# Graph attention block: left and right projections in mixed halves, the triangle products as one full and two quarter products, another order and earlier loads

## The chip, the core and the metric

The kernel runs on one core of a Trainium2 chip. The metric is the time of one execution on the device in microseconds (us). The engines named below are TensorE (PE in the profile, its weight loads PEld), VectorE (DVE), ScalarE (ACT), GpSimd (POOL) and SyncE (SP), which here only issues DMAs.

## What is computed

64 items, each with 128 rows of 384 features `x` and a 128 x 128 adjacency matrix `adj`. Cut to what matters:

```python
h = relu(layernorm(x))
for l in range(2):                        # graph layers
    a = softmax(h @ h.T / sqrt(384))
    attn = a * adj / (sum(a * adj) + 1e-10)
    hl, hs, hr = h @ Wl.T + bl, h @ Ws.T + bs, h @ Wr.T + br
    ctx = (attn * upper) @ hl + diag(attn) * hs + (attn * lower) @ hr
    h = relu(layernorm(ctx) * g + beta)
x = x + h
h = relu(layernorm(x))
q, k, v = h @ Wq + bq, h @ Wk + bk, h @ Wv + bv    # 12 heads of 32
x = x + softmax(mask(q @ k.T / sqrt(32) + b * adj)) @ v
```

`upper` holds the positions j > i, `lower` those with j < i. So row i of the context takes the left projection of the rows after it and the right projection of those before it.

## The kernel before

Each engine has one instruction stream, written out by hand as a function `step`, which is called for t = 0 to 69. In step t the parts under `on[k]` work on item t - k: seven stages of a software pipeline. Parts of different items stand in one step in the order in which the text has them, and that order is the order on the engine, with semaphores between engines. Two copies of each buffer alternate; the eight PSUM banks are given to the parts by hand.

Per item, TensorE does, for each of the two graph layers, three transposes of the rows (`transpose_rows`, or of `o_rows`), the similarity `h @ h.T` (`similarity`), three row projections of 384 columns (`project_rows`, names `LEFT`, `RIGHT`, `SELF`), the transpose of `delta` (the masked exp) and the context. Then come `project_columns` for Q and K, `project_rows` for V, `scores_of`, the transposes of the probabilities (`transpose_probs`), `apply_probs` and `transpose_out`. Float32 operands are split by hand into a high and a low fp16 part, so that a projection is nine matmuls: three row blocks by three pairs of parts. The context, the transposes and `apply_probs` run in float32; a float32 product leaves two records in the trace.

Small tiles of the array are in use in two places. `scores_of` issues groups of four matmuls that read 32 partitions each and write four banks, all 128 partitions. `apply_probs` issues groups of four that read 128 partitions and write 32 partitions each of one bank. All else uses the full 128 x 128 array.

The context is two float32 products over all 128 rows into one bank, `delta` transposed having been multiplied with both triangles (`tri`, by `mask_deltaT`):

```python
nc.tensor.matmul(dst[:, 0:D], dT[:, 0, :], prj[:, LEFT, :], start=True, stop=False)
nc.tensor.matmul(dst[:, 0:D], dT[:, 1, :], prj[:, RIGHT, :], start=False, stop=True)
```

ScalarE copies projections out of PSUM, does the exps and makes the high parts; VectorE makes the low parts, masks, norms and adds the biases of the right projection; GpSimd adds the biases of the left one and does the small arithmetic of the norms. At the start, weights are split into high and low parts by ScalarE (`w_hi`) and VectorE (`w_lo`), layer by layer. SyncE issues all loads in one queue: x of item 0, then in step 0 all nine weights and the constants, and behind them the adjacency and the x of item 1.

Of the kernel before, what the change touches and what calls it, by code (L numbers as in the profile page):

```python
# [21 lines left out]
LEFT, SELF, RIGHT = range(3)  # L22
QW, KW, VW = 6, 7, 8
SPLIT_ORDER = (LEFT, RIGHT, SELF, 3 + LEFT, 3 + RIGHT, 3 + SELF, QW, KW, VW)
HI, LO = 0, 1
STAGES = 7
FILL = 8
# [3 lines left out]
def graph_block_program(nc: bass.Bass, x, adj, wl, bl, ws, bs, wr, br, ln_w, ln_b,  # L31
                        wq, bq, wk, bk, wv, bv, beta, out):

# [21 lines left out]
    tri = sb("tri", [128, 2, 128])  # L55
# [50 lines left out]
    memsets_made, fills_made = sem("memsets_made"), sem("fills_made")  # L106
# [26 lines left out]
    def counts(eng, t, u, ks):  # L133
        if isinstance(t, int):
            return {k: min(max(t + 1 - k, 0), ITEMS) for k in ks}
        return {k: eng.to_reg(t + (u + 1 - k)) if u + 1 != k else t for k in ks}

    def dma_counts(eng, t, u, ks):
        if isinstance(t, int):
            return {k: 16 * max((t - k) // 2 + 1, 0) for k in ks}  # L140
        return {k: eng.to_reg(t * 8 + 16 * ((u - k) // 2 + 1)) for k in ks}

    def is_step(t, n):
        return isinstance(t, int) and t == n

    def slots(u):
        return [(u - k) % 2 for k in range(STAGES)]

    def run_steps(eng, step):
        for t in range(ITEMS + STAGES - 1):  # L150
            step(t, t, [0 <= t - k < ITEMS for k in range(STAGES)])
# [5 lines left out]
    def _(sp):  # L157
        w_src = [wl[0], ws[0], wr[0], wl[1], ws[1], wr[1], wq, wk, wv]

        def load_weights(first, end):  # L160
            for i in range(first, end):
                n = SPLIT_ORDER[i]
                sp.dma_start(w_raw[i], w_src[n].rearrange("(k p) n -> p k n", p=128)).then_inc(w_loaded[n], 16)

        def load_graph_constants(l):
            for m, b in ((LEFT, bl), (RIGHT, br), (SELF, bs)):
                sp.dma_start(bias3[:, l, m, :], row(b, l)).then_inc(graph_consts_loaded[l], 16)
# [12 lines left out]

        def rows_of(a, item):
            return a[bass.ds(item, 1)].rearrange("o s d -> (o s) d")

        def item_of(t, u, k):
            return t - k if isinstance(t, int) else t + (u - k)

        def step(t, u, on):
            n, p = counts(sp, t, u, (2, 3, 4, 6)), slots(u)
            if on[0]:
# [32 lines left out]
    def _(pe):  # L222
# [61 lines left out]
        def step(t, u, on):  # L284
# [26 lines left out]
            if on[1]:  # L311
                if is_step(t, 1):
                    pe.wait_ge(w_lo_made, SPLIT_ORDER.index(LEFT) + 1)
# [543 lines left out]
```

## Time and profile before

| | before |
|---|---|
| median of 3 runs | 1463.26 us (1462.0 to 1463.94) |
| profiled execution | 1464.12 us |
| its span, first to last instruction | 1462.4 us |
| TensorE busy | 1400.5 us, 96% |
| VectorE busy | 1221.3 us, 84% |
| ScalarE busy | 789.0 us, 54% |
| GpSimd busy | 720.5 us, 49% |
| mean granted TensorE clock | 0.991 of 2.4 GHz |
| DMA | 60.36 MB, 13% of the 16 engines' time |

Busy time is the union of the records of an engine. Matmuls are pipelined, so that a record of TensorE is longer than what it adds to the stream: the distance from one start to the next tells that. The profile's summary gives totals; the table of stretches shows in which of them an engine is busy all the time, and the timeline shows the single places.

### The profile page before, as it was taken

The numbers are of one execution on the slowest core, as the hardware profiler recorded it, in microseconds if no ns is written. First come the engines' busy times: TensorE is split into PE (matmuls) and PEld (weight loads), VectorE is DVE, ScalarE is ACT, GpSimd is POOL, SyncE is SP. The second block draws the span as 40 slices with busy tenths as digits, with TensorE's granted clock in tenths as the row PEclk, the third lists the DMA queues.
The fourth block names the chain that finished last, engine by engine and source line by source line (L and its number), as shares of the span: only waits on it lengthen the run. The fifth ranks groups of instructions, "written<-read, shape, count | busy, mean of one in ns | idle before, by whom it ended". The sixth has DMA issues, their size and how long they took to land. (4 is left out here: it accounts for less than half of the span.)

```text
span 1462.4 us, 39503 instructions
## 1 busy us (share of the span) xinstructions
PE 1400.5 (96%) x14656; PEld 996.6 (68%) x14656; DVE 1221.3 (84%) x4681; ACT 789.0 (54%) x2957; POOL 720.5 (49%) x1291
## 2 busy tenths in 40 slices
PE   0699999999999999999999999999999999999996
PEld 0467677677777767767767767777776776776774
DVE  1688888888888888888888888888888888888884
ACT  1346456546546545655645655654654554565564
POOL 2444544544554555454454454454455455445442
PEclk9899999999999999999999999999999999999998
DMA  7111111111111111111111111111111111111000
GB/s 237 33 27 30 45 38 30 45 38 30 45 37 37 39 43 38 31 45 38 30 45 37 31 45 37 31 45 37 31 44 38 38 37 45 37 31 45 23 13 23
DMA packets 61617, 60.36 MB, mean 41 GB/s; under 512 B 7408, under 2 KB 61424, under 8 KB 61424
## 3 DMA queue, kind: packets, MB, share of 16 engines
q1 hardware_dynamic: 61424, 57.83, 13.1%
q8 instruction: 115, 1.88, 0.5%
q14 instruction: 78, 0.64, 0.2%
HBM read 45.22 MB, written 12.58 MB: 40 GB/s over the span
## 5 line engine op out<-in xcount | busy, mean ns | idle before, releaser
L231 PE MATMUL bank<-w_hi,hT_hi 128*128 128x384 f16 x1344 | 439.7, 327 | 0.0
L231 PE MATMUL bank<-w_lo,hT_hi 128*128 128x384 f16 x1344 | 439.5, 327 | 0.0
L231 PE MATMUL bank<-w_hi,hT_lo 128*128 128x384 f16 x1344 | 439.5, 327 | 0.0
L412 ACT ACTIVATE probs<-scores,s_nbias 128x128 f32<-128x128 f32 x768 | 296.6, 395 | 0.0
L804 POOL TENSOR_TENSOR proj<-proj,bias 128x384 f32<-128x384 f32 x64 | 63.7, 996 | 413.7 <-ACT proj L430 413.7
L437 ACT ACTIVATE proj<-bank 128x384 f32<-128x384 f32 x64 | 31.4, 491 | 359.9 <-PE bank L231 359.9
L240 PE MATMUL bank<-hT_hi,w_hi 128*128 128x128 f16 x1152 | 202.3, 221 | 3.6 <-DVE hT_lo L521 3.6
L240 PE MATMUL bank<-hT_lo,w_hi 128*128 128x128 f16 x1152 | 202.3, 221 | 0.0
L240 PE MATMUL bank<-hT_hi,w_lo 128*128 128x128 f16 x1152 | 202.3, 221 | 0.0
L231 PEld LDWEIGHTS bank<-w_lo,hT_hi 128*128 128x128 f16 x1344 | 132.0, 98 | 96.4 <-issue 29.1
L231 PEld LDWEIGHTS bank<-w_hi,hT_hi 128*128 128x128 f16 x1344 | 135.7, 101 | 84.9 <-issue 1.0
L231 PEld LDWEIGHTS bank<-w_hi,hT_lo 128*128 128x128 f16 x1344 | 131.9, 98 | 87.7 <-issue 1.4
L544 DVE CUSTOM_DVE_ANT_0 scores<-bank,adj_bias 128x128 f32<-128x128 f32 x768 | 178.3, 280 | 0.7 <-PE bank L263 0.7
L521 DVE SCALAR_TENSOR_TENSOR hT_lo<-bank,hT_hi 128x384 f16<-128x384 f32 x192 | 107.0, 557 | 66.1 <-ACT hT_hi L467 29.1
L412 ACT ACTIVATION_READ_ACCUMULATOR probs<-scores,s_nbias 128x1 f32 x768 | 149.4, 195 | 0.0
L269 PE MATMUL bank<-ident,probs 128*128 128x128 f32 x768 | 119.6, 278 | 3.0 <-ACT v_rows L461 1.1
L439 ACT ACTIVATE proj<-bank 128x384 f32<-128x384 f32 x64 | 31.5, 493 | 163.4 <-PE bank L231 163.4
L240 PEld LDWEIGHTS bank<-hT_hi,w_hi 128*128 128x128 f16 x1152 | 113.8, 99 | 3.9 <-DVE w_lo L517 3.8
L240 PEld LDWEIGHTS bank<-hT_lo,w_hi 128*128 128x128 f16 x1152 | 113.7, 99 | 1.5
L240 PEld LDWEIGHTS bank<-hT_hi,w_lo 128*128 128x128 f16 x1152 | 113.7, 99 | 0.0
L255 PE MATMUL bank<-proj,deltaT 128*128 128x384 f32 x256 | 103.6, 486 | 0.0
L256 PE MATMUL bank<-proj,deltaT 128*128 128x384 f32 x256 | 103.5, 486 | 0.0
(120 smaller groups left out, 3389.4 us busy)
## 6 DMA issues: line engine op xcount, KB each, us to landing
x_in<-in_x SPq DMA_DIRECT2D x128, 192.0 KB, 2.5
adj_in<-in_adj SPq DMA_DIRECT2D x192, 64.0 KB, 2.3
out<-y_out SPq DMA_DIRECT2D x64, 192.0 KB, 1.9
w_room<-in_L_gnn_Wl SPq DMA_DIRECT2D x1, 576.0 KB, 4.8
w_room<-in_L_gnn_Wr SPq DMA_DIRECT2D x1, 576.0 KB, 6.2
w_room<-in_L_gnn_Ws SPq DMA_DIRECT2D x1, 576.0 KB, 7.2
scores<-in_L_gnn_Wl SPq DMA_DIRECT2D x1, 576.0 KB, 10.5
scores<-in_L_gnn_Wr SPq DMA_DIRECT2D x1, 576.0 KB, 11.5
```

The costliest lines, as they stand in the source:

```text
L231: last = nc.tensor.matmul(dst[:, 0:D], h[a][:, k, :], w_part[b][:, n, k, :], start=(k == 0 and (a, b) == (HI, HI)), stop=(k == KT - 1 and ...
L240: last = nc.tensor.matmul(dst[:, m * S:(m + 1) * S], w_part[a][:, n, k, m * 128:(m + 1) * 128], h[b][:, k, :], start=(k == 0 and (a, b) == ...
L255: nc.tensor.matmul(dst[:, 0:D], dT[:, 0, :], prj[:, LEFT, :], start=True, stop=False)
L256: nc.tensor.matmul(dst[:, 0:D], dT[:, 1, :], prj[:, RIGHT, :], start=False, stop=True).then_inc(done, 1)
L269: last = nc.tensor.transpose(dst[:, k * S:(k + 1) * S], probs[s][:, r, k, :], ident[:, :])
L412: last = nc.scalar.activation(probs[s][:, r, k, :], scores[s][:, r, k, :], ACT.Exp, bias=s_nbias[s][:, r, k:k + 1], scale=A_SCALE, accum_o ...
L437: nc.scalar.activation(proj[0][p[2]][:, LEFT, :], bank[1][:, 0:D], ACT.Copy).then_inc(proj_copied[0][LEFT], 1)
L439: nc.scalar.activation(proj[0][p[2]][:, SELF, :], bank[1][:, 0:D], ACT.Copy).then_inc(proj_copied[0][SELF], 1)
L521: nc.vector.scalar_tensor_tensor(h[LO][:, :, :], tiles(b), 0.0, h[HI][:, :, :], ALU.max, ALU.subtract).then_inc(made, 1)
L544: last = nc.vector.tensor_tensor_reduce(out=scores[s][:, r, k, :], in0=b[:, k * S:(k + 1) * S], in1=adj_bias[s][:, :], scale=1.0, scalar=- ...
L804: nc.gpsimd.tensor_tensor(proj[1][p[2]][:, LEFT, :], proj[1][p[2]][:, LEFT, :], bias3[:, 1, LEFT, :], ALU.add).then_inc(proj_biased[1][LEF ...
```

## The change

1. The left and right projections are made half and half. `MIX` holds, in rows 0 to 63, the right projection and in rows 64 to 127 the left one; `REST` the other way round. `project_halves` issues nine pairs of matmuls, each pair one half of the output partitions with one weight matrix and the other half with the other.
2. `context` is one full product of `MIX` with a mask `TRI_MIX` (for source rows 0 to 63 the lower triangle, for 64 to 127 the upper), plus two products of 64 x 64 for `REST`: source rows and target rows both 0 to 63, or both 64 to 127. Outside these two blocks the `REST` mask is zero.
3. The two masks are put together from `above_below` by four VectorE copies at the start; the biases are loaded in halves (eight loads per layer instead of five).
4. The loads: x of items 0 and 1 and their adjacency first, then the attention constants, the constants of layer 1, the weights of layer 2, its constants, the attention weights. The first three weights are issued from ScalarE's queue. ScalarE and VectorE do the high and low parts of the first h ahead of the weight splits.
5. Nine stages instead of seven, and another order and bank assignment in every `step`; waits that the order implies are left out where all stages are on.

```diff
+        def project_halves(dst, h, first, last_, done):
+            for k in range(KT):
+                for a, b in ((HI, HI), (HI, LO), (LO, HI)):
+                    for half, n in ((slice(0, HALF), first), (slice(HALF, S), last_)):
+                        last = nc.tensor.matmul(dst[half, 0:D], h[a][:, k, half], w_part[b][:, n, k, :],
+                                                start=(k == 0 and (a, b) == (HI, HI)),
+                                                stop=(k == KT - 1 and (a, b) == (LO, HI)))
+            last.then_inc(done, 1)
...
         def context(dst, dT, prj, done):
-            nc.tensor.matmul(dst[:, 0:D], dT[:, 0, :], prj[:, LEFT, :], start=True, stop=False)
-            nc.tensor.matmul(dst[:, 0:D], dT[:, 1, :], prj[:, RIGHT, :], start=False, stop=True).then_inc(done, 1)
+            nc.tensor.matmul(dst[:, 0:D], dT[:, TRI_MIX, :], prj[:, MIX, :], start=True, stop=False)
+            for half in (slice(0, HALF), slice(HALF, S)):
+                last = nc.tensor.matmul(dst[half, 0:D], dT[half, TRI_REST, half], prj[half, REST, :], start=False, stop=True)
+            last.then_inc(done, 1)
...
+            if is_step(t, 0):
+                for i in range(2):
+                    sp.dma_start(x_in[0][i][:, :], rows_of(x, i)).then_inc(x_loaded[0][i], 16)
+                for i in range(2):
+                    for j in (0, 2):
+                        sp.dma_start(adj_in[j][i][:, :], rows_of(adj, i)).then_inc(adj_loaded[j][i], 16)
+                load_attention_constants()
+                load_graph_constants(0)
+                load_weights(sp, 3, 6)
+                load_graph_constants(1)
+                load_weights(sp, 6, 9)
...
+            if on[5]:
+                pe.wait_ge(hT_lo_made[1], n[5])
+                similarity(bank[0], hT[1][p[5]], u_done[1])
+                pe.wait_ge(att_made, n[8])
+                project_halves(bank[5], hT[1][p[5]], 3 + RIGHT, 3 + LEFT, proj_done[1][MIX])
...
+        load_weights(act, 0, 3)
+        run_steps(act, step)
```

TensorE in the steady part, before: the context of the second graph layer with the last projection matmul ahead of it and the first ones of the next projection. `deltaT` is the masked, transposed delta, `hT` the transposed rows.

```order
L231 MATMUL bank<-w_hi,hT_1_lo 128x384
L255 MATMUL bank<-proj_1,deltaT_1 128x384
L256 MATMUL bank<-proj_1,deltaT_1 128x384
L231 MATMUL bank<-w_hi,hT_0_hi 128x384
L231 MATMUL bank<-w_lo,hT_0_hi 128x384
L231 MATMUL bank<-w_hi,hT_0_lo 128x384
```

The same place afterwards; `x2` is a pair of matmuls.

```order
L235 MATMUL bank<-w_hi,hT_1_lo 128x384
L269 MATMUL bank<-proj_1,deltaT_1 128x384
L271 MATMUL bank<-proj_1,deltaT_1 64x384 x2
L244 MATMUL bank<-w_hi,hT_0_hi 64x384 x2
L244 MATMUL bank<-w_lo,hT_0_hi 64x384 x2
L244 MATMUL bank<-w_hi,hT_0_lo 64x384 x2
```

The second full product has become a pair of quarters, and a projection in halves follows it without a full matmul between.

TensorE around the product with the probabilities (`probsT` with `v_rows`, tiles of 32 columns), before:

```order
L231 MATMUL bank<-w_hi,hT_0_lo 128x384
L225 MATMUL bank<-ident,h_rows_1 128x128 x3
L275 MATMUL bank<-probsT,v_rows 32x128 x8
L225 MATMUL bank<-ident,h_rows_1 128x128 x3
L275 MATMUL bank<-probsT,v_rows 32x128 x4
L269 MATMUL bank<-ident,probs 128x128 x3
```

And afterwards:

```order
L229 MATMUL bank<-ident,h_rows_1 128x128 x3
L269 MATMUL bank<-proj_0,deltaT_0 128x384
L271 MATMUL bank<-proj_0,deltaT_0 64x384 x2
L291 MATMUL bank<-probsT,v_rows 32x128 x8
L285 MATMUL bank<-ident,probs 128x128 x3
L291 MATMUL bank<-probsT,v_rows 32x128 x4
L235 MATMUL bank<-w_hi,hT_0_hi 128x384
```

The quarters of the first layer's context now stand directly ahead of the 32-column tiles, and the V projection behind them.

SyncE's queue at the start, afterwards (before, the nine weights and all constants stand between the two x loads):

```order
L192 DMA x_in_0<-in_x 128x384
L192 DMA x_in_1<-in_x 128x384
L195 DMA adj_in_0<-in_adj 128x128 x2
L195 DMA adj_in_1<-in_adj 128x128 x2
L173 DMA bv_rows<-in_L_gnn_bv 128x384
L175 DMA bqk<-in_L_gnn_bq 128x3x1
L176 DMA bqk<-in_L_gnn_bk 128x3x1
L177 DMA beta_col<-in_L_gnn_beta 128x1
L167 DMA bias<-in_L_gnn_br 64x384
```

The x of item 1 has moved to the front, and the attention constants from the end to ahead of the first biases.

## Rows read from the trace of the kernel before

**Rows 1.** Table of stretches: length, then busy us (instructions) by engine, clock, DMA.
```profile
30.80:80.00 49.20, 32.46 (x207) 21.50 (x208) 33.46 (x70) 14.87 (x30) 22.28 (x32) 0.83 0.13 36
...
120.00:1400.00 1280.00, 1280.00 (x13515) 913.28 (x13513) 1114.96 (x4307) 714.24 (x2714) 655.08 (x1178) 1.00 0.13 38
1400.00:1462.40 62.40, 48.42 (x547) 34.37 (x544) 36.83 (x161) 33.02 (x127) 19.24 (x30) 0.93 0.05 17
```

**Rows 2.** Timeline of TensorE, one period: start, us, engine, line, operation, out<-in, count.
```profile
700.82 0.49 PE L225 MATMUL bank<-ident,h_rows 128*128 128x128 f32 x3
701.24 0.65 PE L275 MATMUL bank<-probsT,v_rows 128*32 128x128 f32 x16
701.82 0.55 PE L225 MATMUL bank<-ident,h_rows 128*128 128x128 f32 x3
702.29 0.43 PE L275 MATMUL bank<-probsT,v_rows 128*32 128x128 f32 x8
702.65 0.55 PE L269 MATMUL bank<-ident,probs 128*128 128x128 f32 x3
703.03 0.22 PE L249 MATMUL bank<-hT_hi 128*128 128x128 f16 x1
...
722.51 0.49 PE L225 MATMUL bank<-ident,h_rows 128*128 128x128 f32 x3
```

**Rows 3.** Table of stretches: PE, PEld, DVE, ACT, POOL in that period.
```profile
700.82:722.51 21.69, 21.69 (x230) 15.48 (x229) 18.96 (x75) 12.06 (x47) 11.18 (x21) 1.00 0.13 38
```

**Rows 4.** Timeline of TensorE, transposes between full matmuls.
```profile
705.38 0.49 PE L225 MATMUL bank<-ident,o_rows 128*128 128x128 f32 x3
705.71 0.22 PE L240 MATMUL bank<-hT_hi,w_hi 128*128 128x128 f16 x1
```

**Rows 5.** Timeline of TensorE, into and out of the scores.
```profile
710.82 0.33 PE L231 MATMUL bank<-w_hi,hT_lo 128*128 128x384 f16 x1
711.07 0.23 PE L263 MATMUL bank<-kT_hi,qT_hi 32*128 32x128 f16 x4
...
711.53 0.22 PE L263 MATMUL bank<-kT_hi,qT_lo 32*128 32x128 f16 x4
711.68 0.33 PE L303 MATMUL bank<-ident,delta 128*128 128x128 f32 x1
711.85 0.33 PE L231 MATMUL bank<-w_hi,hT_hi 128*128 128x384 f16 x1
```

**Rows 6.** Timeline of TensorE, a context and the projection behind it.
```profile
713.32 0.81 PE L255 MATMUL bank<-proj,deltaT 128*128 128x384 f32 x2
713.96 0.81 PE L256 MATMUL bank<-proj,deltaT 128*128 128x384 f32 x2
714.61 0.33 PE L231 MATMUL bank<-w_hi,hT_hi 128*128 128x384 f16 x1
714.77 0.33 PE L231 MATMUL bank<-w_lo,hT_hi 128*128 128x384 f16 x1
```

**Rows 7.** Timeline of the head; in brackets idle time before, and what ended it.
```profile
15.36 1.16 ACT L399 ACTIVATE bias<-bias 128x1152 f32<-128x1152 f32 x1 [4.77 <-DMA shift<-in_L_gnn_ln_b]
18.15 1.40 SPq L172 DMA_DIRECT2D bv_rows<-in_L_gnn_bv  x1
24.54 0.44 SPq L210 DMA_DIRECT2D adj_in<-in_adj  x1
29.85 0.56 DVE L559 BATCH_NORM_STATS2 stats<-x_in 128x6 f32<-128x384 f32 x1 [25.68 <-DMA x_in<-in_x]
30.89 0.87 PE L225 MATMUL bank<-ident,h_rows 128*128 128x128 f32 x3 [30.89 <-DVE h_rows L573]
37.40 0.29 DVE L525 CUSTOM_DVE_ANT_0 delta<-e_rows,adj_in 128x128 f32<-128x128 f32 x1
44.09 0.49 PE L225 MATMUL bank<-ident,h_rows 128*128 128x128 f32 x3
54.59 0.52 PE L231 MATMUL bank<-w_hi,hT_hi 128*128 128x384 f16 x1
```

## What the change will do to the time

> **What bounds the kernel now.** The first view to read is the table of stretches [rows 1]. From 120 to 1400 us the matmul engine is busy for all of 1280 us; only the ramp at the start and the one at the end hold idle time. So the next view is the timeline of that engine over one period. The three transposes of h_rows at 700.82 come again at 722.51 [rows 2], so an item costs 21.69 us, and 64 items are 1388.2 of the 1462.4 us span. The other 74.2 us are the two ramps. In the same period the vector engine is busy for 18.96 us [rows 3], ScalarE and GpSimd for 12 us or less. They decide nothing while the matmul engine never waits. Hence two questions: does the change shorten or lengthen what TensorE issues per item, and what does it do to the ramps?
>
> "Busy" hides one thing. A matmul's record is longer than its share of the stream, so the time from one start to the next has to be read. Three fp32 transposes take 0.33 us from start to start [rows 4], 0.11 each. Around the small tiles this does not hold. The sixteen 32-column records at 701.24 last 0.58 us until the next start, the eight at 702.29 last 0.36 [rows 2]. The difference, eight records in 0.22 us, says that four tiles go through together in 0.11 us; and 0.14 us of each stretch is no work but the way out of the tiles. Over the whole place, 700.82 to 703.03, 2.21 us hold 9 transposes (0.99) and 6 passes of four tiles (0.66): 0.56 us are lost at four changes of tile shape, 0.14 each. At the scores [rows 5] 710.82 to 711.85 is 1.03 us, of which one projection matmul is 0.16, nine groups of four 32-row tiles 0.52 (eight of them start within 0.46) and a transpose 0.11: 0.24 lost at two changes, 0.12 each.
>
> **The change part by part.**
>
> *Projections in halves.* Four of the seven row projections of an item (left and right, both layers) become 9 pairs of 64-column matmuls over the same 384 moving columns. One after the other, a pair would cost two starts of 0.16 us (714.61 to 714.77 [rows 6]) instead of one: 9 x 0.16 x 4 = 5.8 us per item. Together, it costs one. The nearest row is the one of the 32-column tiles, each with its own moving data, of which four run in the time of one [rows 2]; I take no cost. A gain is excluded, since the columns streamed are the same.
>
> *Context.* Now two full fp32 products, 713.32 to 713.96 and on to 714.61 [rows 6], 0.645 us each. Afterwards one full product and two quarters of 64 rows by 64 columns, each still with 384 moving columns. In sequence the quarters cost 1.29 us, together 0.645, and the latter would leave the context where it is. Less than that, half of 0.645, would need the price to fall with the rows used. The nearest row speaks against it: the 32-row tiles of the scores take 0.0575 us a group of 128 columns [rows 5], what full matmuls of that width take. I take 0.645: no gain in the very place that the edit names.
>
> The Trainium skill speaks against the change here. "TensorEngine Tiling (Array Packing)", Restrictions and Gotchas, says that different row tiles cannot access the same PSUM bank simultaneously; the two quarters are different row tiles and add into one bank. The scores' row tiles each write a bank of their own, so no row here tests it. By this rule the sum would be that of the rival on quarters in sequence.
>
> *Changes of tile shape.* This is the term that decides. Before, an item has six: into and out of the scores, twice into and out of the 32-column tiles. Afterwards, by the order of the engine's instructions, there are twelve: into MIX and REST of the second layer, out to the delta transpose, into the scores, out, from the full product to the quarters, from them to MIX of the first layer, out of REST, again to the quarters, from them to the 32-column tiles, out, in, out. Six more at 0.12 to 0.14 us. I take 0.12, since the new ones mostly lead to matmuls of 384 columns, behind which the next weight load has room. 6 x 0.12 = 0.72 us per item, 46 us over 64 items. Ends: 0.09 (the way in alone: 700.82 to 701.24 less three transposes) gives 35 us, 0.14 gives 54.
>
> *New order on the other engines.* Their work is the same but for four small copies at the start. Biases, copies and statistics keep their counts. VectorE has 21.69 - 18.96 = 2.7 us to spare per item, 3.4 in the longer period. TensorE waits for nothing in the period now, so no wait can be won back. What can be lost is a rival below.
>
> *Early loads.* In the head, VectorE waits 25.68 us for the x of item 1 [rows 7], whose load is queued behind 23 weight and constant loads. The h_rows of item 0 stand behind that wait on VectorE, so TensorE starts at 30.89. The change puts two x and four adjacency loads first and issues the first three weights from ScalarE's queue. The new head: x of item 0 is read at 3.4 us as now, transposes by 6 to 7, first similarity near 8, the first three low parts by 12. The next gate is ScalarE, whose scale of the first biases now stands ahead of the first exp. Those biases were ready for it at 15.36 us. Now they are issued behind the attention constants, which take 24.54 - 18.15 = 6.4 us to issue, and as eight loads rather than five: about 14.6 us when the last is issued, and 17 to 24 when it has landed. I take 19, so the first delta comes near 21 us, against 37.40. Behind it stand the self projection (nine matmuls, at half clock twice 0.16 us each, an estimate), a few transposes and the context (1.3): its end is near 25.6. From the end of the first context, where the transposes at 44.09 start, to the first projection of layer 2 at 54.59 it was 10.5 us. Of that some 1.5 go, because the low part of h now stands ahead of the weight splits. First projection of layer 2: about 34.6 instead of 54.6, so 20 us won; 12 to 26 with the ends of the landing. The later ramp has its stall for the attention weights before and after, and TensorE works in five of the stages in both, so I leave the 16.7 us idle of 30.8 to 80 (less its share in the 20) and the 14 us at the end as they are.
>
> **Sum**, against the profiled execution's own 1464.12 us: + 46 - 20 = 1490; that execution lies 0.9 us above the median, so 1489.
>
> **Rivals.**
>
> *Quarters in sequence.* Both contexts take 0.645 us more: 2 x 0.645 x 64 = 83 us, 1572. For it: two row tiles add into one bank, which the kernel never did. Against it: they write separate partitions.
>
> *Cheap changes of shape: faster.* It ends on the other side where a change costs less than 20 / (6 x 64) = 0.052 us. The mechanism would be that from one tile shape to another (quarters to halves, quarters to 32 columns) nothing drains, and that at the new places, in front of 384-column matmuls, the weight load which is exposed at the transposes is hidden. At 0 the time is 1443, at 0.02 it is 1451. Against it: 0.09 us stands even at the way in, where only a small load follows. Quarters at half price would give 1489 - 41 = 1448, much the same.
>
> *VectorE late in the new order.* At the end of a step TensorE's last halves wait for the normalised output to leave its bank, behind ScalarE's copies and VectorE's low parts. If an item waits half of a 0.56 us VectorE operation such as the statistics [rows 7] there, 64 x 0.3 = 19 us: 1508.
>
> *Early loads that bring nothing.* If the first biases or the weights of layer 2 land near 36 us, the head stays: 1509.
>
> *Halves in sequence.* 5.8 x 64 = 374 us: above 1800.
>
> **How the numbers follow.** Forecast 50%, its own range 1473 to 1505 by the two prices' ends. Cheap changes 20%, VectorE late 9%, quarters in sequence 8%, no gain in the head 7%, halves in sequence 3%, something I have not seen 3%. A measurement here can tell 0.2%, 3 us, from no change. A range of 1444 to 1512 takes in the forecast, most of the faster case, VectorE's and the head's, and leaves out the two sequences. Faster by over 0.2%: 21%; within: 6%, where head and changes of shape cancel; slower: 73%.
>
> **What would show it.** A period near 22.4 us, read between two equal places of TensorE's timeline, and no idle time within. 64-column records in pairs, nine pairs in 1.5 us. The quarter records, from the first one to the first projection behind, in 0.65 us plus the changes; 1.3 means sequence, 0.3 the half price. About 0.1 us without a start at each of the twelve places. First transposes before 8 us, first projection of layer 2 near 35. I would be wrong in the sum's first term if the period stayed at 21.7, and in the second if the first projection of layer 2 stayed past 45.

## The result and the profile after

| | before | after |
|---|---|---|
| median | 1463.6 us (1462.0 to 1463.95, 4 runs) | 1505.09 us (1504.64 to 1506.63, 4 runs) |
| profiled execution, its span | 1464.12, 1462.4 us | 1504.64, 1502.9 us |
| time per item (TensorE) | 21.69 us | 22.43 us |
| the two ramps: span less 64 items | 74.2 us | 67.4 us |
| mean granted TensorE clock | 0.991 | 0.984 |

The change makes the kernel slower: after / before is 1.0285, 95% interval 1.0273 to 1.0297, which is 41.5 us. The forecast was 1489 us, 26 us slower, with a range of 1444 to 1512. Direction and range held. The two terms did not hold equally well: 64 x (22.43 - 21.69) = 47.4 us were added in the period, where 46 had been forecast; the ramps gave back 6.8 us, where 20 had been forecast.

The page of after gives the totals, in its first part:

```profile
span 1502.9 us, 44583 instructions
PE 1451.5 (97%) x17216; PEld 994.6 (66%) x17216; DVE 1207.8 (80%) x4685; ACT 798.5 (53%) x2957; POOL 707.8 (47%) x1291
```

The table of stretches of after answers to [rows 1] and [rows 3]. Columns: from:to, length, busy us (instructions) of PE, PEld, DVE, ACT, POOL, granted clock, DMA share, GB/s:

```profile
120.00:1400.00 1280.00, 1280.00 (x15355) 880.70 (x15353) 1067.77 (x4168) 699.63 (x2626) 626.69 (x1140) 1.00 0.12 37
20.00:40.00 20.00, 6.13 (x19) 2.91 (x19) 2.58 (x10) 1.82 (x5) 2.45 (x4) 0.52 0.63 177
708.16:730.59 22.43, 22.43 (x271) 15.44 (x271) 18.69 (x74) 12.26 (x46) 10.95 (x21) 1.00 0.12 37
```

As before, TensorE is busy for all 1280 us of the middle, and in one period the other engines are busy for about as long as they were (VectorE 18.69 us against 18.96, ScalarE 12.26 against 12.06, GpSimd 10.95 against 11.18). The period grew on TensorE. The second row shows the head: from 20 to 40 us TensorE works for 6.13 us, at a granted clock of 0.52 (about the lower level, 1.2 GHz).

The timeline of TensorE in after answers to [rows 2] and [rows 6]. Columns: start, us, engine, line, operation, out<-in, shape, count. The first and the last row are the same place of two neighbouring items:

```profile
708.16 0.81 PE L269 MATMUL bank<-proj,deltaT 128*128 128x384 f32 x2
708.90 0.86 PE L271 MATMUL bank<-proj,deltaT 64*64 64x384 f32 x4
709.69 0.35 PE L244 MATMUL bank<-w_hi,hT_hi 128*64 128x384 f16 x2
...
712.48 0.33 PE L244 MATMUL bank<-w_hi,hT_lo 128*64 128x384 f16 x2
712.74 0.55 PE L285 MATMUL bank<-ident,probs 128*128 128x128 f32 x3
...
730.59 0.81 PE L269 MATMUL bank<-proj,deltaT 128*128 128x384 f32 x2
```

Three things are to be seen. From 709.69 to 712.48 start 17 pairs of halves: 2.79 / 17 = 0.164 us a pair, so the two halves of a pair run at the same time. From 708.16 to 709.69 are 1.53 us, which hold the full product, both quarters and two changes of tile shape. If the full product takes 0.645 us (as in [rows 6]) and the two quarters together also 0.645, then 0.24 is left for two changes, 0.12 each. This place alone can't tell a quarter's price from that of a change; the runs below can. Quarters in sequence would need 1.94 us without any change. And from the last pair to the transposes are 0.26 us, of which the pair itself is 0.16: 0.10 for a change.

The timeline of all engines in the head of after answers to [rows 7]. In brackets: idle time before the instruction, and what ended it. SPq is the queue in which SyncE issues loads:

```profile
6.80 0.88 PE L229 MATMUL bank<-ident,h_rows 128*128 128x128 f32 x3 [6.80 <-DVE h_rows L726]
...
18.04 1.16 ACT L418 ACTIVATE bias<-bias 128x1152 f32<-128x1152 f32 x1 [6.68 <-DMA shift<-in_L_gnn_ln_b]
21.04 2.45 SPq L209 DMA_DIRECT2D x_in<-in_x  x1
32.37 0.56 DVE L714 BATCH_NORM_STATS2 stats<-x_in 128x6 f32<-128x384 f32 x1 [18.99 <-DMA x_in<-in_x]
...
33.51 0.29 DVE L541 CUSTOM_DVE_ANT_0 delta<-e_rows,adj_in 128x128 f32<-128x128 f32 x1
33.87 0.47 PE L339 MATMUL bank<-ident,delta 128*128 128x128 f32 x1 [17.11 <-DVE delta_sum L541]
...
48.98 0.53 PE L244 MATMUL bank<-w_hi,hT_hi 128*64 128x384 f16 x2 [1.97 <-DVE w_lo L533]
```

TensorE starts at 6.80 us instead of 30.89. The first biases are scaled at 18.04, near the 19 taken. But the first delta, which was to follow at 21, comes at 33.51. VectorE has the statistics of the next item's x in front of it and waits 18.99 us for that x. This x is that of item 2. The change put the x of items 0 and 1 ahead of the weights; the third x is issued at 21.04 us, behind the loads that stand before it in SyncE's queue, and is there at 32.37. That is 11.3 us from issue to use, where the page gives 2.5 us as the median of all x loads from issue to landing: the DMA engines are busy for 63% of the stretch from 20 to 40 us. It is the wait of [rows 7] (25.68 us, for the x of item 1), one item later. The first projection of layer 2 then starts at 48.98 us instead of 54.59.

### The profile page after: what moved, and what is told of

The parts are those of the page before. It is cut to its first block and busy times, and to the rows that moved or that the text cites. A ratio compares the mean times of both kernels' runs of the same rounds, so it can differ in the third digit from the quotient of the medians.

```text
span 1502.9 us, 44583 instructions
## 1 busy us (share of the span) xinstructions
PE 1451.5 (97%) x17216; PEld 994.6 (66%) x17216; DVE 1207.8 (80%) x4685; ACT 798.5 (53%) x2957; POOL 707.8 (47%) x1291
## 5 line engine op out<-in xcount | busy, mean ns | idle before, releaser
L823 POOL TENSOR_TENSOR proj<-proj,bias 128x384 f32<-128x384 f32 x64 | 63.7, 996 | 446.6 <-ACT proj L440 446.6
L244 PE MATMUL bank<-w_hi,hT_hi 128*64 128x384 f16 x1536 | 257.6, 332 | 4.0 <-DVE w_lo L533 4.0
L244 PE MATMUL bank<-w_lo,hT_hi 128*64 128x384 f16 x1536 | 254.4, 328 | 0.0
L244 PE MATMUL bank<-w_hi,hT_lo 128*64 128x384 f16 x1536 | 254.3, 328 | 0.0
L443 ACT ACTIVATE proj<-bank 128x384 f32<-128x384 f32 x64 | 31.4, 491 | 405.0 <-PE bank L244 405.0
L235 PE MATMUL bank<-w_hi,hT_hi 128*128 128x384 f16 x576 | 190.1, 330 | 0.4 <-DVE ctx L675 0.4
L235 PE MATMUL bank<-w_lo,hT_hi 128*128 128x384 f16 x576 | 188.8, 328 | 0.0
L235 PE MATMUL bank<-w_hi,hT_lo 128*128 128x384 f16 x576 | 188.6, 327 | 0.0
L244 PEld LDWEIGHTS bank<-w_hi,hT_hi 128*64 128x64 f16 x1536 | 87.0, 110 | 80.9 <-issue 37.7
L244 PEld LDWEIGHTS bank<-w_hi,hT_lo 128*64 128x64 f16 x1536 | 87.6, 111 | 38.5
L793 POOL TENSOR_TENSOR proj<-proj,bias 128x384 f32<-128x384 f32 x64 | 65.1, 1017 | 101.0 <-ACT proj L456 101.0
```

The lines of the kernel that those rows point to most:

```text
L235: last = nc.tensor.matmul(dst[:, 0:D], h[a][:, k, :], w_part[b][:, n, k, :], start=(k == 0 and (a, b) == (HI, HI)), stop=(k == KT - 1 and ...
L244: last = nc.tensor.matmul(dst[half, 0:D], h[a][:, k, half], w_part[b][:, n, k, :], start=(k == 0 and (a, b) == (HI, HI)), stop=(k == KT - ...
L443: nc.scalar.activation(proj[0][p[4]][:, MIX, :], bank[2][:, 0:D], ACT.Copy).then_inc(proj_copied[0][MIX], 1)
L793: nc.gpsimd.tensor_tensor(proj[0][p[3]][:, SELF, :], proj[0][p[3]][:, SELF, :], bias3[:, 0, SELF, :], ALU.add).then_inc(proj_biased[0][SEL ...
L823: nc.gpsimd.tensor_tensor(proj[1][p[3]][:, MIX, :], proj[1][p[3]][:, MIX, :], bias3[:, 1, MIX, :], ALU.add).then_inc(proj_biased[1][MIX], 1)
```

## Experiments

Theory: the loss is TensorE's changes of tile shape, at about 0.12 us each; the gain in the head is small because of the x of item 2. Rival: the new order, by a wait in some loop through the other engines, lengthens the period. A period is the distance between two equal rows of TensorE one item apart. Each ratio is against runs of before that were made together with the run; their medians were 1463.60 us for after, 1463.89 for full_context, full_all, x2_early and before_x12, 1463.75 for before_halves, before_tiles, before_merged and before_head, and 1464.38 for the other three.

### Undoing the tiles in the new order

**full_context** keeps everything of after, but makes the second triangle product with the full array. Two changes of shape fewer per item; the halves stay.

```diff
-            for half in (slice(0, HALF), slice(HALF, S)):
-                last = nc.tensor.matmul(dst[half, 0:D], dT[half, TRI_REST, half], prj[half, REST, :], start=False, stop=True)
-            last.then_inc(done, 1)
+            nc.tensor.matmul(dst[:, 0:D], dT[:, TRI_REST, :], prj[:, REST, :], start=False, stop=True).then_inc(done, 1)
```

> The changed kernel with both context products over the full array again (the REST mask is zero outside the two blocks, so the result stays); the projections stay in halves. This takes away two changes of tile shape per item: from the full product to the quarters, twice, while the way from the quarters to what follows stays as a way into other tiles. Theory (quarters run together and cost what a full product costs, changes cost about 0.12 us each): period 22.43 - 0.2 to 0.3 = 22.1 to 22.2 us, time 1505 - 13 to 19, about 1489. Rival, quarters in sequence: period down by 1.3 us, time near 1422. Rival, a pair of quarters is cheaper than a full product: period up, by 0.4 us if it takes half, time near 1530.

**full_all** also makes the projections whole again (left in MIX's place, right in REST's, with masks to match), with the new order and loads kept. Six changes fewer.

```diff
-            for m, first, last in ((MIX, br, bl), (REST, bl, br), (SELF, bs, bs)):
+            for m, first, last in ((MIX, bl, bl), (REST, br, br), (SELF, bs, bs)):
...
-                    for half, n in ((slice(0, HALF), first), (slice(HALF, S), last_)):
-                        last = nc.tensor.matmul(dst[half, 0:D], h[a][:, k, half], w_part[b][:, n, k, :],
+                    for n in (last_,):
+                        last = nc.tensor.matmul(dst[:, 0:D], h[a][:, k, :], w_part[b][:, n, k, :],
```

> The changed kernel with full projections and full context products, so with six changes of tile shape per item as before, but with its new order, banks and loads. Theory (the loss is in the changes of tile shape alone): period back to 21.69 us, time 1505 - 64 x 0.74 = 1457 to 1458. Rival, the new order itself makes TensorE lose time: period above 21.9 us, time above 1470. If the halves themselves cost something beyond the changes of shape, the period falls by more than the six changes at 0.12 us explain, below 21.6.

| | changes of shape per item | period | median | ratio to before, 95% |
|---|---|---|---|---|
| after | 12 | 22.43 us | 1505.09 us | 1.0285 (1.0273 to 1.0297) |
| full_context | 10 | 22.20 us | 1489.79 us | 1.0175 (1.016 to 1.019) |
| full_all | 6 | 22.51 us | 1505.83 us | 1.0287 (1.0269 to 1.0304) |

full_context gains 15.3 us, 0.12 us per change and item, as expected. So a full product costs what a pair of quarters costs, to within the uncertainty of a change's price: at half price for the quarters, the period would have grown by some 0.4 us. full_all misses its expectation of 1457: it gives all of the gain back, which the theory excludes. The stretch from 120 to 1400 us, of full_context and then of full_all, same columns as above:

```profile
120.00:1400.00 1280.00, 1280.00 (x15265) 905.00 (x15262) 1079.10 (x4217) 705.20 (x2648) 680.69 (x1157) 1.00 0.13 38
```

```profile
120.00:1400.00 1280.00, 1261.49 (x13008) 872.16 (x13006) 1100.00 (x4156) 707.63 (x2622) 655.67 (x1137) 1.00 0.12 37
```

Two equal places one item apart in full_context:

```profile
707.67 0.55 PE L229 MATMUL bank<-ident,h_rows 128*128 128x128 f32 x3
...
729.87 0.55 PE L229 MATMUL bank<-ident,h_rows 128*128 128x128 f32 x3
```

In full_all TensorE is no longer busy throughout: 18.5 us are idle, and as a record is longer than its share of the stream, more than that is lost. The timeline shows one place, and what VectorE and GpSimd do around it (rows between those shown are left out, here and in the next view):

```profile
710.62 0.61 DVE L633 SCALAR_TENSOR_TENSOR scaled<-ctx,mean_var,gain 128x384 f32<-128x384 f32 x1
...
711.79 0.22 DVE L640 RECIPROCAL p_recip<-p_sum 128x12 f32<-128x12 f32 x1
711.93 0.36 DVE L548 TENSOR_TENSOR deltaT<-bank,tri 128x256 f32<-128x256 f32 x1
712.20 0.55 DVE L646 TENSOR_TENSOR proj<-bank,bias 128x384 f32<-128x384 f32 x1
712.22 0.33 PE L235 MATMUL bank<-w_hi,hT_lo 128*128 128x384 f16 x1
712.81 0.55 PE L229 MATMUL bank<-ident,h_rows 128*128 128x128 f32 x3 [0.26 <-DVE proj L646]
713.15 1.00 POOL L791 TENSOR_TENSOR proj<-proj,bias 128x384 f32<-128x384 f32 x1 [0.99 <-ACT proj L454]
713.19 0.99 DVE L656 TENSOR_SCALAR s_nbias<-s_max 128x3 f32<-128x3 f32 x1
```

The transposes at 712.81 need the bank that VectorE's bias addition at 712.20 reads. From 712.22 to 712.81 pass 0.59 us, where such a matmul takes 0.16: 0.43 us are lost. VectorE was not idle before it: the scaling, the masked scores of four heads and two smaller operations stand there back to back. Two more places in the same period wait for VectorE:

```profile
718.89 0.62 DVE L695 SCALAR_TENSOR_TENSOR o_rows<-scaled,rstd,shift 128x384 f32<-128x384 f32 x1 [0.79 <-POOL rstd L807]
719.32 0.22 PE L262 MATMUL bank<-hT_hi,hT_lo 128*128 128x128 f16 x1
719.43 0.55 DVE L535 SCALAR_TENSOR_TENSOR hT_lo<-bank,hT_hi 128x384 f16<-128x384 f32 x1
719.57 0.55 PE L229 MATMUL bank<-ident,o_rows 128*128 128x128 f32 x3
720.04 0.23 PE L253 MATMUL bank<-hT_hi,w_hi 128*128 128x128 f16 x1
```

0.25 us from 719.32 to 719.57 where a matmul takes 0.055, and 0.47 to 720.04 where three transposes take 0.33, are 0.19 and 0.14 lost. The three places make 0.76 us, nearly all of the 0.82 us by which the period exceeds before's 21.69.

Is this a floor of the new order? full_context says no: in the same order and with the same loads it keeps a period of 22.20 us with TensorE busy for all 1280 us. With less work for TensorE, full_all is slower than that. What differs most on VectorE is one small operation of the attention stage, L656. All its instances in the middle, with the shortest, median and longest time in ns, in full_context and then in full_all:

```profile
L656 DVE TENSOR_SCALAR s_nbias<-s_max x58: 159/161/167, 130.8 to 1396.4; 128x3 f32<-128x3 f32 x58
```

```profile
L656 DVE TENSOR_SCALAR s_nbias<-s_max x57: 166/992/998, 128.0 to 1388.1; 128x3 f32<-128x3 f32 x57
```

In full_all it starts at 713.19, just behind the start of GpSimd's bias addition at 713.15, and ends with it at about 714.2. In full_context the same operation is done at 708.22, before that addition starts at 708.43. So the operation takes 0.83 us more per item where it falls behind GpSimd's, and VectorE is what TensorE waits for. That this is the cause of the longer period is argued from the rows and not shown: no run moved either of the two. What the two runs do show is that the order as such holds nothing back at 22.20 us, so that nothing points to a part of it in after's 22.43. To see what the tiles cost with nothing else changed, they have to be put into before's order.

### The tiles alone, in before's order

**before_halves** is before with its projections of left and right in mixed halves, the masks and the halved bias loads that go with them, and both products full. Five more changes of shape. **before_tiles** has the quarters too, eight more.

```diff
-                project_rows(bank[4], hT[1][p[2]], 3 + LEFT, proj_done[1][LEFT])
+                project_halves(bank[4], hT[1][p[2]], 3 + RIGHT, 3 + LEFT, proj_done[1][LEFT])
...
-                project_rows(bank[2], hT[1][p[2]], 3 + RIGHT, proj_done[1][RIGHT])
+                project_halves(bank[2], hT[1][p[2]], 3 + LEFT, 3 + RIGHT, proj_done[1][RIGHT])
```

and in before_tiles alone:

```diff
-            nc.tensor.matmul(dst[:, 0:D], dT[:, 1, :], prj[:, RIGHT, :], start=False, stop=True).then_inc(done, 1)
+            for half in (slice(0, HALF), slice(HALF, S)):
+                last = nc.tensor.matmul(dst[half, 0:D], dT[half, 1, half], prj[half, RIGHT, :], start=False, stop=True)
```

> The kernel before, in its own order, with the left and right projections in mixed halves and the masks and bias loads that go with them; both context products stay full, the result stays. Its TensorE order then has 11 changes of tile shape per item instead of 6 (into the halves ahead of the scores, and into, out, into, out around the delta transpose of the first layer). Theory (a change costs about 0.12 us, the halves nothing): period 21.69 + 5 x 0.12 = 22.3 us, time 1464 + 38 = 1502. If the changes cost nothing by themselves and the longer period of the changed kernel is due to its order alone: 1464. If halves cost in themselves: above 1510.

> As the one with halves, and the second context product as two quarters: the whole change of the tiles in the order of the kernel before, 14 changes of tile shape per item. Theory: period 21.69 + 8 x 0.12 = 22.65 us, time 1464 + 61 = 1525, slower than the changed kernel, whose order puts halves side by side and so needs 12. Rival (tiles alone cost nothing): 1464. A pair of quarters that is cheaper or dearer than the full product shows against the run with halves by anything but 3 changes, 0.36 us per item.

The timeline of TensorE, two equal places one item apart, in before_halves and then in before_tiles:

```profile
712.45 0.33 PE L332 MATMUL bank<-ident,delta 128*128 128x128 f32 x1
...
734.76 0.33 PE L332 MATMUL bank<-ident,delta 128*128 128x128 f32 x1
```

```profile
701.23 0.33 PE L334 MATMUL bank<-ident,delta 128*128 128x128 f32 x1
...
723.94 0.33 PE L334 MATMUL bank<-ident,delta 128*128 128x128 f32 x1
```

| | changes | period | per added change | median | ratio, 95% |
|---|---|---|---|---|---|
| before | 6 | 21.69 us | | 1463.6 us | |
| before_halves | 11 | 22.31 us | 0.62 / 5 = 0.124 us | 1502.63 us | 1.0266 (1.0251 to 1.0282) |
| full_context | 10 | 22.20 us | 0.51 / 4 = 0.128 us | 1489.79 us | 1.0175 (1.016 to 1.019) |
| after | 12 | 22.43 us | 0.74 / 6 = 0.123 us | 1505.09 us | 1.0285 (1.0273 to 1.0297) |
| before_tiles | 14 | 22.71 us | 1.02 / 8 = 0.128 us | 1528.17 us | 1.0442 (1.0425 to 1.046) |

The two new runs came out near what was expected (1502 and 1525). TensorE is busy for all 1280 us of the middle in both, and order and loads are those of before, but for the biases. An added change costs 0.12 to 0.13 us on average, in either order. Single places differ: a way in or out of the halves costs 0.10 us (0.26 less 0.16, as from 712.48 to 712.74 in after), the way out of the quarters about 0.15 (0.79 less 0.645, from 708.90 to 709.69). From before_halves to before_tiles, two full products become quarters and three changes are added, for 0.40 us: the quarters neither add nor save more than some hundredths of a us. The changes are enough to explain the longer period; the new order saves two of them against before_tiles.

### The head

**x2_early** is after with the x of item 2 issued behind the first layer's constants, once its buffer is free.

```diff
+                sp.wait_ge(h_made[0], 1)
+                sp.dma_start(x_in[0][0][:, :], rows_of(x, 2)).then_inc(x_loaded[0][0], 16)
...
-            if on[1] and t >= 3:
+            if on[1] and t >= 4:
```

> The changed kernel with one load moved: the x of item 2 is issued behind the first constants instead of behind all weights. Theory (the head lost its gain because VectorE waits 19 us for this x in front of the first nbias and delta): the wait goes, the first delta comes near 20 us instead of 33.5, and 10 to 13 us of the time go, if nothing else is late: about 1493. Rival, the constants or weights of the second layer are the next gate just behind: a gain under 4 us.

Median 1490.94 us, ratio 1.0182 (1.0167 to 1.0197): 14.2 us faster than after, with the same period of 22.43 us. The timeline of its head:

```profile
18.52 0.56 DVE L716 BATCH_NORM_STATS2 stats<-x_in 128x6 f32<-128x384 f32 x1 [5.34 <-DMA x_in<-in_x]
...
20.02 0.48 PE L341 MATMUL bank<-ident,delta 128*128 128x128 f32 x1 [3.24 <-DVE delta_sum L543]
```

The first delta's transpose starts at 20.02 instead of 33.87: 13.9 us, all of which arrive at the end. The wait for the x of item 2 was the gate, and without it the forecast of the head holds: the first delta is there before 21 us, and the first projection of layer 2 starts at 35.37, where 34.6 had been forecast:

```profile
35.37 0.53 PE L246 MATMUL bank<-w_hi,hT_hi 128*64 128x384 f16 x2 [1.98 <-DVE w_lo L535]
```

Its span of 1489.5 us less 64 x 22.43 leaves 54.0 us for the ramps, 20.2 less than before's 74.2: the 20 of the forecast.

**before_x12** asks whether the x loads alone make the head. It is before with the x of item 1 right behind that of item 0, and that of item 2 behind the first constants.

```diff
-                sp.dma_start(x_in[0][p[0]][:, :], rows_of(x, item_of(t, u, 0))).then_inc(x_loaded[0][p[0]], 16)
+                for i in ([0, 1] if t == 0 else [t] if t >= 3 else []):
+                    sp.dma_start(x_in[0][i % 2][:, :], rows_of(x, i)).then_inc(x_loaded[0][i % 2], 16)
...
+                sp.wait_ge(h_made[0], 1)
+                sp.dma_start(x_in[0][0][:, :], rows_of(x, 2)).then_inc(x_loaded[0][0], 16)
```

> The kernel before with x of item 1 loaded right behind x of item 0, and x of item 2 behind the first constants; nothing else changed. Theory: its head too stood on these two loads (25.7 us of VectorE waiting), so that the first transposes come near 7 us instead of 31; the splits of the first weights and the biases gate next, first projection of the second layer near 35 to 42 instead of 54.6: gain 12 to 20 us, time 1444 to 1451. Rival, the order of the steps in the ramp gives it back: under 5 us.

1461.23 us, ratio 0.9978 (0.9969 to 0.9987): 2.7 us are won, where 12 to 20 were expected. The timeline of GpSimd and VectorE names the next gate:

```profile
31.18 0.26 POOL L743 TENSOR_SCALAR beta_scaled<-beta_col 128x1 f32<-128x1 f32 x1 [26.01 <-DMA beta_col<-in_L_gnn_beta]
...
33.18 0.57 POOL L800 TENSOR_TENSOR rstd<-var_eps,neg_half 128x1 f32<-128x1 f32 x1
33.79 0.55 DVE L576 TENSOR_SCALAR h_rows<-x_in,mean_var,rstd 128x384 f32<-128x384 f32 x1 [13.92 <-POOL rstd L800]
```

GpSimd waits 26.01 us for a constant of the attention stage, which no item needs yet, and behind it in its queue stands the `rstd` for which VectorE waits 13.92 us. Here three queues stand in line: SyncE's loads, GpSimd's constants, VectorE's statistics.

**before_head** therefore gives before all of the new loads (two x and four adjacency loads first, attention constants next, three weights from ScalarE's queue), and the x of item 2 behind the first constants.

```diff
+                load_attention_constants()
+                load_graph_constants(0)
+                sp.wait_ge(h_made[0], 1)
+                sp.dma_start(x_in[0][0][:, :], rows_of(x, 2)).then_inc(x_loaded[0][0], 16)
+                load_weights(sp, 3, 6)
+                load_graph_constants(1)
+                load_weights(sp, 6, 9)
...
+        load_weights(act, 0, 3)
```

> The kernel before with the loads of the head in the changed kernel's way (x and adjacency of items 0 and 1 first, then attention constants, first weights from ScalarE's queue), and x of item 2 behind the first constants. Against the run in which only the two x loads were moved (2.7 us gained, with VectorE waiting 13.9 us for GpSimd, which stood at the attention constants): theory, that wait goes too, and 10 to 16 us are gained, time 1448 to 1454. Rival, the layer's weight splits ahead of the low part keep the ramp where it was: under 5 us.

1450.21 us, ratio 0.9906 (0.9891 to 0.9921): 13.5 us faster than before, as expected. The longest wait that VectorE has left in its head is for ScalarE's high part of h, which stands behind the weights' high parts and the biases there:

```profile
19.58 0.56 DVE L528 SCALAR_TENSOR_TENSOR hT_lo<-bank,hT_hi 128x384 f16<-128x384 f32 x1 [7.45 <-ACT hT_hi L473]
```

### Fewer changes of shape instead of more

If a change costs 0.12 us, the two into and out of the second stretch of 32-column tiles [rows 2] can be saved. **before_merged** issues the third group of `apply_probs` right behind the first two: four changes per item instead of six.

```diff
+                apply_probs(bank[2], 2, p[4]).then_inc(pv_done, 1)
...
-            if on[4]:
-                apply_probs(bank[2], 2, p[4]).then_inc(pv_done, 1)
```

> The kernel before with its third group of products with the probabilities right behind the first two, ahead of the transposes of h_rows: 4 changes of tile shape per item instead of 6, nothing else. Theory: period 21.69 - 2 x 0.14 = 21.41 us, time 1464 - 18 = 1446. Rival: TensorE then waits elsewhere, because VectorE's order was made for 21.7 us: less than 5 us gained.

1468.12 us, ratio 1.003 (1.002 to 1.0039): not 1446 as expected but slower than before, though two changes are gone. The timeline of TensorE shows a new wait:

```profile
705.34 0.22 PE L249 MATMUL bank<-hT_lo,hT_hi 128*128 128x128 f16 x1
705.39 0.22 PE L249 MATMUL bank<-hT_hi,hT_lo 128*128 128x128 f16 x1
705.74 0.55 PE L281 MATMUL bank<-ident,oT 128*128 128x128 f32 x3
```

Matmuls of this width follow each other at 0.055 us, but from 705.39 to 705.74 it is 0.35: the transposes of `oT` wait 0.3 us for ScalarE's copy, whose input and queue have moved against each other. **merged_swap** moves that copy ahead of a high part on ScalarE:

```diff
+            if on[5]:
+                act.wait_ge(pv_done, n[5])
+                nc.scalar.activation(oT[p[5]][:, :, :], tiles(bank[2]), ACT.Copy).then_inc(oT_made, 1)
```

> The kernel before with the third group of products merged with the first two (4 changes of tile shape per item), and on ScalarE the copy of the attention output moved ahead of the high part of the second h. In the run with the merging alone the period was 21.75 us: 0.28 us won at the changes, and 0.3 us of TensorE waiting for that copy in front of the output's transposes. Theory: the wait goes, the period is 21.4 us, time 1464 - 18 = 1446. Rival: TensorE then waits for h_rows or for VectorE somewhere else and the period stays at 21.7.

1457.8 us, ratio 0.9957 (0.9942 to 0.9972), period 21.59: 0.10 us less than before, where 0.29 were expected (21.4). The timeline of TensorE at the place:

```profile
722.51 0.22 PE L249 MATMUL bank<-hT_hi,hT_lo 128*128 128x128 f16 x1
722.57 0.50 PE L281 MATMUL bank<-ident,oT 128*128 128x128 f32 x3
723.08 0.23 PE L240 MATMUL bank<-hT_hi,w_hi 128*128 128x128 f16 x1
```

The wait ahead of the `oT` transposes is gone; but these take 0.51 us to the next start, where three take 0.33 [rows 4]. So 0.18 us are now lost in front of the Q projection, which needs the low part that VectorE makes from ScalarE's high part, and that was moved back by the copy.

**new_order_four** has all that the theory asks for, in after's order: whole projections and products, merged groups (four changes) and x2_early's load; ScalarE has one more wait, for the transposes that now stand behind the merged groups. It tells whether TensorE's waits in full_all go when it has still less to do.

> The changed kernel's order with full projections and contexts, groups merged (4 changes of tile shape) and x of item 2 early. TensorE's own work per item is 21.4 us then. Theory from the run with full projections in that order (period 22.3 to 22.6 us with TensorE waiting): the new order is held by a loop through VectorE and ScalarE near 22.3 us, so the period stays at 22.2 to 22.5 and the time is 1505 - 14 (the head) = 1490. Rival, the waits there came from the six changes' places only: period 21.5, time 1435.

1493.86 us, ratio 1.02 (1.0183 to 1.0217): near the 1490 expected, and far from the rival's 1435. Its stretch from 120 to 1400 us, and two equal places one item apart:

```profile
120.00:1400.00 1280.00, 1251.70 (x13012) 874.42 (x13010) 1094.10 (x4149) 701.72 (x2602) 657.73 (x1135) 1.00 0.12 37
```

```profile
701.95 0.55 PE L231 MATMUL bank<-ident,h_rows 128*128 128x128 f32 x3 [0.25 <-DVE proj L648]
705.24 0.34 PE L237 MATMUL bank<-w_hi,hT_hi 128*128 128x384 f16 x1 [0.18 <-DVE ctx L675]
...
724.50 0.55 PE L231 MATMUL bank<-ident,h_rows 128*128 128x128 f32 x3 [0.25 <-DVE proj L648]
```

TensorE has two changes less per item than in full_all and idles for 28.3 us instead of 18.5; the period is 22.55, no shorter than that of full_all. What is taken from TensorE turns into waits for VectorE, here for `proj` and `ctx`. VectorE's `s_nbias` is drawn out here too, to a mean of 0.98 us. The gain against full_all, 12 us, is that of the x load (14.2) less the slightly longer period.

**best_both** puts together what helped, in before's order: before_head, merged_swap, and in the ramp the high and low parts of h ahead of the weight splits.

```diff
             if on[1]:
+                act.wait_ge(tr_done[0], n[1])
+                nc.scalar.activation(hT[0][p[1]][HI][:, :, :], tiles(bank[0]), ACT.Relu).then_inc(hT_hi_made[0], 1)
                 if is_step(t, 1):
                     split_weights(0, 3)
                     scale_bias3(0)
-                act.wait_ge(tr_done[0], n[1])
-                nc.scalar.activation(hT[0][p[1]][HI][:, :, :], tiles(bank[0]), ACT.Relu).then_inc(hT_hi_made[0], 1)
...
             if on[1]:
+                dve.wait_ge(hT_hi_made[0], n[1])
+                low_part(bank[0], hT[0][p[1]], hT_lo_made[0])
                 if is_step(t, 1):
                     split_weights(0, 3)
-                dve.wait_ge(hT_hi_made[0], n[1])
-                low_part(bank[0], hT[0][p[1]], hT_lo_made[0])
```

> The kernel before with full projections, the early loads of the head, the merged groups with the swapped copy, and the high and low parts of h ahead of the weight splits in the ramp. Theory, the gains add up: 1450 (the run with the head's loads) - 18 (changes of tile shape) - 5 to 8 (splits behind the low parts; TensorE waited 12.6 us there) = 1424 to 1430, 2.3 to 2.7% below the kernel before. Rival, the ramp's wait moves to the weights' low parts: 1432.

1441.88 us (1441.68 to 1442.41), ratio 0.9849 (0.9835 to 0.9864): 22.5 us faster than before and 63 faster than after. Its period is that of merged_swap:

```profile
698.87 0.27 PE L324 MATMUL bank<-ident,delta 128*128 128x128 f32 x1
...
720.46 0.27 PE L324 MATMUL bank<-ident,delta 128*128 128x128 f32 x1
```

64 x 21.59 = 1381.8 of a span of 1440.7 leave 58.9 us for the ramps, against 74.2 before and 60.5 in before_head (a span of 1448.7 us less 64 x 21.69). It misses the expectation of 1424 to 1430 by 12 to 18 us. 11.5 of them are merged_swap's lost 0.18 us per item; the rest is that the high and low parts ahead of the splits gained 1.6 us in the ramps, where 5 to 8 were expected.

## Why the prediction was right, and where it was wrong

- **"I take no cost" for the halves**: right. A pair starts every 0.164 us, and in before's order the five added changes, at the price that the other runs give, explain the whole difference of before_halves.
- **Quarters at 0.645 us for both, "no gain in the very place that the edit names"**: right; 1.53 us for the full product, both quarters and two changes, and full_context and before_tiles leave no room for half the price or for sequence. That is no gain from reading half the rows and no sequence either. The Trainium skill's rule ("TensorEngine Tiling (Array Packing)", Restrictions and Gotchas), by which different row tiles cannot use one PSUM bank at the same time, would have given 1572 us; the trace does not agree with it for two quarters that write separate partitions.
- **"Six more at 0.12 to 0.14 us. I take 0.12"**: right in count and in size, 0.123 us measured. The cover that I hoped for behind the 384-column matmuls shows nowhere, so the cheap rival (below 0.052 us) falls.
- **"New order on the other engines ... They decide nothing"**: right for after, where TensorE is busy for all of the middle and the changes of shape explain the period. The reason given was too weak: it compared busy time, 18.96 us of VectorE against 21.69. In full_all VectorE is busy for 86% of the middle only, and still the period is 0.82 us longer than what TensorE has to do. Had the changes of shape been free, the 1443 us of my cheap rival would not have been sure: full_all, with six changes fewer, took 1505.83. Whether the waits of full_all would have come with the tiles in place is open.
- **"The next gate is ScalarE, whose scale of the first biases now stands ahead of the first exp"**: this is the step that failed. The biases came when forecast (18.04 against 19). But I moved the load of the x of item 1 and did not ask about the one behind it. The x of item 2 is issued at 21.04 us and ready at 32.37, and VectorE has its statistics ahead of the first delta. Instead of 20 us the ramps gave 6.8. x2_early shows the size of this one load, 14.2 us; with it the first projection of layer 2 starts at 35.37 (forecast 34.6, in after 48.98), the ramps give 20.2 us and the kernel takes 1490.94, where the forecast was 1489. The rest of the head's working was right.
- **The total**: 47.4 in place of 46, and 6.8 in place of 20, make 40.6; with the distance of the runs from the profiled execution that is the measured 41.5. Of the miss of 16 us the head has 13.2, the period 1.4. The range held by its width: it had been drawn to take in a head that brings nothing (1509).

What stays open: what makes full_all and new_order_four slow. TensorE's waits for VectorE are seen at two or three places, and one operation of VectorE (`s_nbias` at L656 in full_all) that takes about 0.98 us on average in both runs takes 0.16 in full_context and after. No run moved any of these operations, so the chain from one to the other is argued and not shown.

## What to carry to other kernels

Where TensorE never waits, count its changes of tile shape: here each cost 0.12 to 0.13 us, about as much as a float32 transpose of 128 columns, and tiles that run together gained nothing to set against it. When a load is moved to the front of a ramp, walk every in-order queue on to the item behind the last one moved: the wait goes to the first load that stayed. And an engine that is busy all the time hides what the others would hold back once it has less to do, so an edit to its work should be tried, or undone, in both orders; a wait that then shows up need not be a fixed floor of the order.

## What the runs showed that I had not expected

- Two 64-row, 64-column fp32 tiles that add into one bank at different partitions run together, and take as long as one full product of 384 columns (0.79 us from the first quarter to the next projection, of which about 0.15 is the change behind them).
- A kernel with less work for TensorE can be as slow as one with more: after (22.43 us per item, no wait) and full_all (1261.49 us busy of 1280, 22.51 us per item), while full_context between them takes 22.20.
- An operation of VectorE on 128 x 3 numbers took 0.16 us in one run and 0.99 in another, where it started just behind an addition of GpSimd and ended with it.
- Saving two changes of shape made before slower (1.003) until one copy of another engine had been moved (0.9957). Two changes less on TensorE, 0.24 us or more, were worth 0.10.
- In before_x12 GpSimd stood for 26.01 us at a small constant of a later stage and held up the norms of an early item; the loads of x alone were worth 2.7 us, with the constants and weights moved too they were worth 13.5.
